# A macaron block on one core: a new schedule of side work, layernorm steps and the head's weight preparation

## The edit

All tables of the steady schedule get new entries. In the head the query weights are scaled by ScalarE head by head instead of by GpSimd at once, the projection weights are turned after the first layernorm's turns, the weight load is split in two, the low parts of the later weights are made in the first slot, and there are more products that only keep TensorE busy (`keep_warm`). In both ends VectorE alone squares the second halves, which it shared with GpSimd, and its steps stand in another order. Cut to its core:

```diff
 TBEAT = [
     [1, 2, 2, 5, 5],
-    [1, 1, 3, 3, 5], [1, 1, 4, 5, 5], [1, 2, 4, 5, 5], [1, 2, 2, 5, 5], [0, 2, 3, 4, 5], [1, 1, 4, 5, 5], [1, 1, 3, 3, 5],
+    [1, 1, 3, 5, 5], [1, 1, 4, 4, 5], [0, 1, 3, 4, 5], [1, 2, 3, 3, 5], [0, 2, 2, 3, 4], [1, 3, 4, 5, 5], [0, 1, 4, 4, 5],
 ]
-ACCBEAT = [7, 6, 6, 6, 6, 6, 11, 11]
+ACCBEAT = [7, 6, 8, 8, 11, 7, 11, 8]
 PEORDER = [
-    ["DTA", "TDA", "TAD", "DTA", "ADT", "TAD"],
+    ["ADT", "ATD", "ATD", "ATD", "TAD", "ATD"],
...
 ACTORDER = [
-    ["STE", "STE", "SET", "TES", "TES", "SET"],
+    ["ETS", "STE", "STE", "SET", "ETS", "STE"],
...
 SIDE = [
-    (0, 0, "q", 0, 0), (0, 1, "k", 0, 0), (0, 2, "v", 0, 0), (0, 4, "pv", 0, 0), (0, 4, "v", 1, 0),
+    (0, 0, "q", 0, 0), (0, 1, "k", 0, 0), (0, 2, "v", 0, 0), (0, 4, "v", 1, 0), (0, 4, "pv", 0, 0),
     (0, 5, "t1", 0, 1),
-    (1, 0, "q", 0, 0), (1, 1, "k", 0, 0), (1, 2, "fc1", 0, 1), (1, 4, "fc1", 1, 1), (1, 4, "pv", 0, 0),
+    (1, 0, "q", 0, 0), (1, 2, "fc1", 0, 1), (1, 2, "k", 0, 0), (1, 4, "pv", 0, 0), (1, 5, "fc1", 1, 1),
     (1, 5, "fc1", 2, 1),
-    (2, 0, "fc1", 3, 1), (2, 0, "k", 0, 0), (2, 1, "ot", 0, -1), (2, 2, "y1", 0, 1), (2, 3, "q", 0, 0),
-    (2, 4, "y1", 1, 1), (2, 4, "pv", 0, 0), (2, 5, "v", 0, 0), (2, 5, "t3", 0, -1),
-    (3, 0, "q", 0, 0), (3, 1, "k", 0, 0), (3, 3, "v", 1, 0), (3, 4, "pv", 0, 0), (3, 5, "fc3", 0, -1),
+    (2, 0, "fc1", 3, 1), (2, 0, "q", 0, 0), (2, 1, "ot", 0, -1), (2, 2, "y1", 0, 1), (2, 2, "k", 0, 0),
+    (2, 3, "v", 0, 0), (2, 4, "pv", 0, 0), (2, 5, "y1", 1, 1),
+    (3, 0, "q", 0, 0), (3, 1, "t3", 0, -1), (3, 2, "k", 0, 0), (3, 4, "v", 1, 0), (3, 4, "pv", 0, 0),
+    (3, 5, "fc3", 0, -1),
...
     (6, 4, "t2", 0, 1),
-    (7, 0, "q", 0, 1), (7, 1, "v", 0, 0), (7, 2, "k", 0, 1), (7, 3, "pv", 0, 0), (7, 4, "v", 1, 0),
+    (7, 0, "v", 0, 0), (7, 0, "q", 0, 1), (7, 3, "k", 0, 1), (7, 4, "pv", 0, 0), (7, 4, "v", 1, 0),
 ]
-SPIKE1 = [(2, 4), (3, 4), (4, 2), (5, 0), (6, 0), (6, 1)]
-SPIKE3 = [(6, 4), (7, 1), (7, 3), (8, 4), (9, 2), (9, 4)]
-LN1 = dict(stats=(0, 0), aggregate=(0, 3), rstd=(0, 3), normalise=(0, 4))
-LN2 = dict(stats=(6, 1), aggregate=(6, 2), rstd=(6, 2), normalise=(6, 4))
-LN3 = dict(stats=(2, 2), aggregate=(2, 4), rstd=(2, 4), normalise=(2, 4))
+SPIKE1 = [(3, 4), (4, 1), (4, 3), (4, 3), (4, 4), (5, 4)]
+SPIKE3 = [(6, 4), (7, 3), (8, 3), (8, 4), (9, 2), (9, 4)]
+LN1 = dict(stats=(0, 0), aggregate=(0, 2), rstd=(0, 3), normalise=(0, 4))
+LN2 = dict(stats=(5, 4), aggregate=(6, 1), rstd=(6, 4), normalise=(6, 4))
+LN3 = dict(stats=(2, 2), aggregate=(2, 3), rstd=(2, 4), normalise=(2, 4))
...
# VectorE, both ends: the squares of the second half, all here now
-                for n in range(spike_ops):
-                    spike_step(w, b, n, 0)
-                    if n in (1, 3):
-                        square_part(n)
+                spike_step(w, b, 0, 0)
+                square_part(0)
+                spike_step(w, b, 1, 0)
+                for i in range(1, FC):
+                    square_part(i)
+                for n in range(2, spike_ops):
+                    spike_step(w, b, n, 0)
+                spike_step(w, b, 0, 1)
                 finish(0)
-                between()
-                for n in range(spike_ops):
+                for n in range(1, spike_ops):
                     spike_step(w, b, n, 1)
+                    if n - 1 < len(between):
+                        between[n - 1]()
                 finish(1)
...
# VectorE, first slot
+            def later_weights(k):
+                others = slice(2 * P, INNER)
+                if k == 2:
+                    weights_low(0, wq_hi, wq_lo, others, (s_wq_hi, 2), s_wrest)
+                elif k == 4:
+                    weights_low(1, wk_hi, wk_lo, others, (s_wk_hi, 1), s_wrest)
...
# VectorE, head
                 norm2_stats(1)
+                norm2_aggregate(1)
                 norm2_normalise(0)
-                norm2_aggregate(1)
-                weights_low(0, wq_hi, wq_lo, others, (s_wq_hi, 2), s_wrest)
                 norm2_normalise(1)
-                weights_low(1, wk_hi, wk_lo, others, (s_wk_hi, 1), s_wrest)
+                weights_low(0, wq_hi, wq_lo, second_pair, (s_wq_hi, 2), s_wsecond)
+                weights_low(1, wk_hi, wk_lo, second_pair, (s_wk_hi, 1), s_wsecond)
...
# ScalarE, head
-                act.wait_ge(s_wT, 2)
-                act.copy(wproj[:, :, :].rearrange("p t c -> p (t c)"), score_bank[1][:, :]).then_inc(s_wproj_out, 1)
...
+            def scale_queries(first, end):
+                for h in range(first, end):
+                    cols = slice(h * DH, (h + 1) * DH)
+                    ins = act.mul(w_raw[:, cols], w_raw[:, cols], -SCALE / SLOPES[h])
+                ins.then_inc(s_scaled, 1)
...
# GpSimd, head
-                for h in range(HEADS):
-                    ins = pool.memset(query_scale[:, h * DH:(h + 1) * DH], -SCALE / SLOPES[h])
-                ins.then_inc(s_scale, 1)
...
-                pool.tensor_tensor(w_raw[:, 0:INNER], w_raw[:, 0:INNER], query_scale, ALU.mult).then_inc(s_scaled, 1)
-                square_second(1, 0)
```

More of the change, by code:

```diff
@@ L66 @@
     [1, 2, 2, 5, 5],
[L67 to L73, removed]
+    [1, 1, 3, 5, 5],
+    [1, 1, 4, 4, 5],
+    [0, 1, 3, 4, 5],
+    [1, 2, 3, 3, 5],
+    [0, 2, 2, 3, 4],
+    [1, 3, 4, 5, 5],
+    [0, 1, 4, 4, 5],
 ]
-ACCBEAT = [7, 6, 6, 6, 6, 6, 11, 11]
+ACCBEAT = [7, 6, 8, 8, 11, 7, 11, 8]
 OUTEV = (2, 1)
 PEORDER = [
-    ["DTA", "TDA", "TAD", "DTA", "ADT", "TAD"],
[L79 to L85, removed]
+    ["ADT", "ATD", "ATD", "ATD", "TAD", "ATD"],
+    ["ADT", "DAT", "TDA", "TDA", "DTA", "TDA"],
+    ["ADT", "TAD", "TAD", "ATD", "TAD", "TAD"],
+    ["ATD", "ADT", "ADT", "DTA", "TDA", "DAT"],
+    ["DAT", "ATD", "ATD", "ATD", "ADT", "TDA"],
+    ["TAD", "DAT", "ATD", "DAT", "TDA", "ADT"],
+    ["TAD", "DTA", "ADT", "TAD", "ATD", "ATD"],
+    ["TAD", "DAT", "ADT", "DTA", "TAD", "ATD"],
 ]
 ACTORDER = [
-    ["STE", "STE", "SET", "TES", "TES", "SET"],
[L89 to L95, removed]
+    ["ETS", "STE", "STE", "SET", "ETS", "STE"],
+    ["STE", "STE", "STE", "STE", "TES", "SET"],
+    ["STE", "STE", "SET", "STE", "TES", "SET"],
+    ["STE", "SET", "SET", "SET", "SET", "SET"],
+    ["SET", "SET", "STE", "SET", "ETS", "STE"],
+    ["STE", "STE", "STE", "SET", "EST", "TSE"],
+    ["ETS", "STE", "ETS", "SET", "EST", "STE"],
+    ["TES", "STE", "TES", "SET", "STE", "STE"],
 ]
@@ L210, in weights_twice @@
             return (("qk".index(kind) * 2 + low) * 2 + h) * P
-        w_raw = prob[:, :, :, :].rearrange("p a h n -> p (a h n)")[:, 0:3 * INNER]
-        wo_raw = prob[:, :, :, :].rearrange("p a h n -> p (a h n)")[:, 3 * INNER:4 * INNER]
+        w_raw = prob[:, 1, :, :].rearrange("p h n -> p (h n)")[:, 0:2 * INNER]
+        wv_raw = prob[:, 0, :, :].rearrange("p h n -> p (h n)")[:, 0:INNER]
+        wo_raw = probT[:, 2:4, :].rearrange("p t n -> p (t n)")
         fc_raw, proj_raw = probT[:, 0, :], probT[:, 1, :]
-        query_scale = probT[:, 2:4, :].rearrange("p t n -> p (t n)")
-        s_wfc, s_wproj, s_wqkv, s_wo, s_stored = (sem(n) for n in ("s_wfc", "s_wproj", "s_wqkv", "s_wo", "s_stored"))
+        s_wfc, s_wproj, s_wqkv, s_wv, s_wo, s_stored = (
+            sem(n) for n in ("s_wfc", "s_wproj", "s_wqkv", "s_wv", "s_wo", "s_stored"))
         s_keys = [[sem(f"s_keys_{n}{h}") for h in range(2)] for n in ("even", "odd")]
@@ L239, in macaron_kernel @@
                                                                "stats2", "mv2", "ve2", "rstd2")}
-        s_scale, s_scaled, s_wrest, s_square = sem("s_scale"), sem("s_scaled"), sem("s_wrest"), sem("s_square")
+        s_scaled, s_wsecond, s_wrest = sem("s_scaled"), sem("s_wsecond"), sem("s_wrest")
         s_wq_hi, s_wk_hi, s_wv_hi = sem("s_wq_hi"), sem("s_wk_hi"), sem("s_wv_hi")
@@ L423, in _ @@
             sp.dma_start(proj_raw, w_proj).then_inc(s_wproj, 16)
-            sp.dma_start(w_raw, w_qkv).then_inc(s_wqkv, 16)
+            sp.dma_start(w_raw, w_qkv[:, 0:2 * INNER]).then_inc(s_wqkv, 16)
+            sp.dma_start(wv_raw, w_qkv[:, 2 * INNER:3 * INNER]).then_inc(s_wv, 16)
             sp.dma_start(bias[:, :], b_out.rearrange("(a c) -> a c", a=1).to_broadcast([P, C])).then_inc(s_wo, 16)
@@ L503, in qk_tile @@
                     pe.wait_ge(s_xhi[2], b + 1)
+                if (b, p) == (0, 2):
+                    pe.wait_ge(s_wrest, 2)
                 hi, lo, done = (wq_hi, wq_lo, s_q) if kind == "q" else (wk_hi, wk_lo, s_k)
@@ L609, in slot, with block_by_halves @@
                         between(k)
-            def block_by_halves(w, b, made):
+            def block_by_halves(w, b, made, between=None):
                 e = 0 if w == 1 else 1
@@ L636, in y_half @@
                             pe.wait_ge(first["hid"], e * FC + i + 1)
-                        elif i % 2 == 0:
-                            pe.wait_ge(s_hid[w], b * FC + i + 2)
                         else:
-                            pe.wait_ge(s_square, e * FC // 2 + i // 2 + 1)
```

(91 more changed lines are left out.)

## The program it belongs to

```python
def ffn(x):                       # W_fc 512x128, W_proj 128x512
    h = square(relu(x @ W_fc.T))
    y = h @ W_proj.T
    # five steps: mem = 0.9*mem + y - (mem > 1);  spk = mem_new > 1
    return sum(spks) / 5

def attn(x):                      # 16 heads of 64, causal, with a slope per head
    q, k, v = split(x @ w_qkv)
    sim = (q * SCALE) @ k.T - abs(i - j) * slopes      # masked above the diagonal
    return softmax(sim) @ v @ w_out + b_out

x = x + 0.5 * ffn(layernorm(x))
x = x + attn(layernorm(x))
x = x + 0.5 * ffn(layernorm(x))
```

## Baseline

| what | value |
|---|---|
| median of 3 runs | 1597.48 us (1597.27 to 1598.37) |
| the profiled execution: its time, its span | 1597.41 us, 1595.6 us |
| busy in the span: PE, ACT, DVE, POOL | 97%, 82%, 69%, 59% |
| PE busy in 645 to 742 us | 96.13 of 97.00 us |
| granted PE clock, mean; in 10 to 20 us; in 20 to 30 us | 0.996; 0.83; 0.72 |

### Profiler output for the unedited kernel

How to read it: one execution, slowest core, us unless ns; L and a number is a source line. 1 busy time by engine, 2 the same in 40 slices (tenths; PEclk the granted TensorE clock), 3 DMA queues, 4 the chain that set the end, 5 groups by cost and what they waited for, 6 DMA issues and landing times.

```text
span 1595.6 us, 33728 instructions
## 1 busy us (share of the span) xinstructions
PE 1553.5 (97%) x10359; PEld 1249.6 (78%) x10359; DVE 1107.8 (69%) x4085; ACT 1303.9 (82%) x3481; POOL 941.0 (59%) x1276
## 2 busy tenths in 40 slices
PE   7899999999999999999999999999999999999997
PEld 6777877788787878778788787877878787787776
DVE  6576676776767767676676767767676776766745
ACT  4888888888888888888888888888888888888884
POOL 4656556666555666556566556666555665565553
PEclk8999999999999999999999999999999999999999
DMA  3544554444545444544445544454454445444440
GB/s 93 113 101 99 109 108 107 99 102 101 115 97 114 103 97 103 116 100 103 103 101 110 113 101 100 102 107 103 105 117 97 91 103 120 94 106 106 103 107 20
DMA packets 80049, 163.09 MB, mean 102 GB/s; under 512 B 12800, under 2 KB 30848, under 8 KB 79744
## 3 DMA queue, kind: packets, MB, share of 16 engines
q1 hardware_dynamic: 79872, 160.94, 46.8%
HBM read 6.88 MB, written 4.19 MB: 7 GB/s over the span
## 4 chain that ended last, share of the span: by engine, by line
PE 87%; DVE 8%; issue 2%; POOL 1%; ACT 1%; DMA 0%; DVEq 0%; SPq 0%; ACTq 0%; POOLq 0%
PE bank L480 16%; PE bank L494 14%; PE bank L466 11%; PE bank L467 10%; PE bank L446 7%; PE bank L450 7%; PE bank L447 7%; PE bank L539 7%; DVE xn L820 3%; PE bank L549 2%; PE bank L552 2%; PE bank L550 2%; PE bank L522 2%; DVE negsc L787 1%; POOL rstd L1335 1%
## 5 line engine op out<-in xcount | busy, mean ns | idle before, releaser
L1315 POOL TENSOR_TENSOR prob<-prob,rsum 128x512 f32<-128x512 f32 (+3 forms) x1024 | 749.4, 747 | 505.8 <-DVE rsum L796 501.9
L1126 ACT ACTIVATE prob<-negsc,negmax 128x512 f32<-128x512 f32 (+3 forms) x1024 | 574.5, 563 | 154.2 <-DVE negmax L787 150.2
L787 DVE CUSTOM_DVE_ANT_0 negsc<-bank,dist 128x512 f32<-128x512 f32 (+3 forms) x1024 | 468.1, 476 | 0.1
L796 DVE RECIPROCAL rsum<-sums 128x1 f32<-128x1 f32 (+1 forms) x768 | 123.6, 161 | 413.9 <-PE bank L467 399.9
L1137 ACT COPY probT<-bank 128x512 f32<-128x512 f32 x635 | 349.0, 585 | 27.4 <-PE bank L480 23.1
L466 PE MATMUL bank<-keys,queries 128*128 128x256 f32 (+2 forms) x1024 | 348.4, 351 | 0.2 <-issue 0.2
L480 PE MATMUL bank<-ident,prob 128*128 128x128 f32 x2540 | 347.5, 272 | 0.1
L467 PE MATMUL bank<-keys,queries 128*128 128x256 f32 (+2 forms) x1024 | 319.7, 324 | 0.0
L480 PEld LDWEIGHTS bank<-ident,prob 128*128 128x128 f32 x2540 | 296.6, 140 | 22.6 <-POOL prob L1315 0.5
L494 PE MATMUL bank<-probT,vals 128*64 128x512 f32 x2032 | 301.5, 439 | 2.4 <-DVE queries L906 2.4
L494 PEld LDWEIGHTS bank<-probT,vals 128*64 128x64 f32 x2032 | 134.5, 136 | 161.6 <-issue 124.1
(11 more groups left out here) (145 smaller groups left out, 2233.7 us busy)
## 6 DMA issues: line engine op xcount, KB each, us to landing
queries<-queries SPq DMA_DIRECT2D x381, 256.0 KB, 2.9
keys<-k_lo SPq DMA_DIRECT2D x254, 128.0 KB, 2.9
keys<-keys SPq DMA_DIRECT2D x127, 128.0 KB, 3.1
x_in<-in_L_attn_x_dram SPq DMA_DIRECT2D x16, 256.0 KB, 3.0
out_dram<-x SPq DMA_DIRECT2D x15, 256.0 KB, 3.6
prob<-in_L_attn_w_qkv_dram SPq DMA_DIRECT2D x1, 1536.0 KB, 8.6
prob<-in_L_attn_w_out_dram SPq DMA_DIRECT2D x1, 512.0 KB, 9.9
probT<-in_L_ffn_W_fc_dram SPq DMA_DIRECT2D x1, 256.0 KB, 3.3
```

Of the source, the lines that this page charges most:

```text
L787: ins = dve.tensor_tensor_reduce(negsc[:, k % 3, col:col + WIDTH[i]], src, dist[:, N - WIDTH[i]:N], SLOPES[2 * p + h], MASKED, ALU.add, AL ...
L796: dve.reciprocal(rsum[:, p % 2, cols], sums[:, p % 2, cols]).then_inc(s_rsum, 1)
L1126: ins = act.activation(prob[:, p % 2, h, PCOL[i]:PCOL[i] + WIDTH[i]], negsc[:, k % 3, col:col + WIDTH[i]], ACT.Exp, bias=negmax[:, p % 2, ...
L1315: ins = pool.tensor_tensor(pr, pr, rsum[:, p % 2, seg:seg + 1].to_broadcast([P, WIDTH[i]]), ALU.mult)
```

## Expected

TensorE was taken to bound the kernel through the batches; net 8 to 9 us there, 2 plus 1 in the head, perhaps 1 lost in the first slot, 0.5 in the tail: about 11 to 12 us less, 1586 us, range 1572 to 1602.

## Measured

New time over old: 0.982, so faster.

The kernel takes 1568.78 us (1568.44 to 1571.02) where the one before, measured beside it, takes 1597.78: a ratio of 0.982, with an interval of 0.9807 to 0.9834. That is 29.0 us less; the forecast was 11 to 12 us less. The profiled execution took 1571.02 us, the longest of its four, with a span of 1569.2; two of its batches are about 1 us longer than the rest, so the two traces differ by 26.4 us only. From the page of the kernel after: the span, the busy time of all engines, and the chain's shares by engine.

What follows compares the result with a forecast made beforehand.

Steps and rivals of the forecast that it cites:

- The first step, idle time: Between the two ends: TensorE's named waits sum to 14.0 us in 1400 us, and most of them go.
- the first layernorm's earlier aggregate: In the batches: first layernorm's statistics aggregated one beat before GpSimd's reciprocal root; part of winning most of 14.0 us.
- the third block's later turn: In the batches: the turn comes two beats after its normalisation instead of one; part of winning most of 14.0 us.
- a change of bank: In the batches: the pair product that held the first turn's bank takes the other; part of winning most of 14.0 us.
- new waits on other tiles will take back part: net 8 to 9 us: In the batches: reshuffled side work brings new waits, leaving 8 to 9 us of the 14.0 us idle time.
- stalls too short to show as idle: Between the ends: named beside the idle time as the only other thing to win, with no size given.
- The ends: Head and tail: 2 us from GpSimd's scaling going, 1 from earlier first products, 0.5 in the tail; first slot may cost 1.
- 3 us less in the head: Head: 2 us less as GpSimd's scaling of 2.62 us goes away, 1 us more from earlier first products.
- 1 us of it lost in the first slot: First slot: the subtraction of 1.06 us moves there, twice, where it may cost 1 us.
- 0.5 in the tail: Tail: two squares that ran between spike steps at 0.75 and 0.35 us come sooner, 0.5 us less.
- The way to the other side: Batches: second root beside normalisation and turn, spike steps bunched; VectorE late, 1 us more in 16 batches, about 1604; slower 0.21.

## Afterwards

### Why the prediction was wrong in size

The direction was right; 1586 us were forecast, with a range from 1572 to 1602, and 1568.78 were measured. With the new tables alone the kernel took 1573.45 us, 24.2 less than the kernel before; with the new ends alone 1592.60, 5.0 less.

**The main cause.** In the old schedule VectorE aggregated each layernorm's statistics in the very beat in which GpSimd was to take their reciprocal root. GpSimd, in order, stood still for the aggregate (79.6 us between 100 and 1500 us), and its probability products piled up. In the first and the second layernorm they ran beside VectorE's next normalising steps, which took 2.4 to 2.5 us instead of 1.1 to 1.4 in the kernel after. TensorE then waited twice a batch: for the block of the second layernorm, and, before the first layernorm's turn, for a bank that VectorE emptied behind the stretched steps. With aggregate and root a beat apart in all three layernorms and nothing else changed, the kernel took 1581.55 us, 16.3 less. With all new tables but aggregate and root back in one beat, it took 1585.02, so 11.3 of the 24.2 us were lost again. The rest of the 24.2 us, 8 by the one run and 13 by the other, comes from the other entries of the new tables and was not taken apart. That the steps stretch beside the products the runs show; why is argued. The Trainium skill (SBUF — State Buffer, "SBUF: two separate sides") says that GpSimd and a VectorE instruction with two inputs in SBUF, or in a mode that uses two ports, share a pair of ports as an exclusive lock, so that the one that starts second is blocked for the other's whole instruction. The trace agrees in size, with single steps of 0.33 us alone and up to 1.08 us beside GpSimd's products, which take 0.83 us for 128x384; the lock itself no run here shows.

**The first step, idle time: right in kind, wrong in its lever.** The forecast counted 14.0 us of visible waits between the ends, 11.6 for normalised blocks and 2.4 for a bank. It expected most of them to go through the first layernorm's earlier aggregate, the third block's later turn and a change of bank. The 11.6 us stand before the second layernorm's turn: with its root alone one beat later the kernel took 1587.99 us, 9.6 less. The 2.4 us stand before the first layernorm's turn, and it is this one that the earlier aggregate helps. The value tile put before the pair product, which is the change of bank alone, cost 8.6 us. The third block's turn had not waited; it comes three beats after its normalisation now, not two as the forecast has it.

**The step that failed: "new waits on other tiles will take back part: net 8 to 9 us", and with it the 14.0 us as all there was to win.** Nothing that recurs was taken back: TensorE's waits in 100 to 1500 us after the change sum to 4.2 us, and none comes each batch. The new tables gained 24.2 us, more than all the idle time that the waits showed: a batch fell by 1.51 us, of which 0.87 showed as idle. The forecast named stalls too short to show as idle and gave them no price. Counted from start to start of the products, the two waits cost 0.77 and 0.33 us a batch, 1.1 together and so about 16 us in 15 batches: a product's modelled end covers the first part of the wait behind it. The other 0.4 us a batch are spread over many steps and were not taken apart; some 3 us came in the first batch.

**The ends: half of what they gave, and other terms.** Forecast were 3 us less in the head, 1 us of it lost in the first slot, and 0.5 in the tail: 2.5. (With the 8 to 9 us between the ends that makes 10.5 to 11.5 us, not 11 to 12.) With the new ends alone the kernel took 5.0 us less; the end of the program gave 0.7 of it, and the first scores came 6.9 us earlier. In the trace of the whole change they come 7.2 us earlier. Of these, 4.1 are there at the first turn of the second layernorm's block (24.86 us before, 20.80 after). Up to there, among other things, the squares no longer run beside GpSimd's scaling (1.50 us for four, 3.62 before). The 3.1 us behind it fall where the kernel before has 6.8 us at the lower clock and two subtractions in VectorE's way (1.06 and 1.08 us); how they divide was not tried. The lower clock before that, 0.83 in 10 to 20 us, cost nothing that shows: five other kernels with the old head were granted 1.00 there, and their first scores came at 33.3 to 34.2 us, where it was 33.6. With the new ends alone 3.1 us were lost in the first batch, not 1: there TensorE was busy for 3.96 of 7.00 us, and then ran 6.8 us at the lower clock, which the new head does not save but moves behind the first scores. With the two subtractions taken out of the first slot again and put at the end of the head, the first batch got 1.5 us shorter and the head 3.5 us longer (1570.94 us in all); what the lower clock costs there was not held apart.

**The way to the other side, that the second root in the beat of its normalisation would make VectorE late,** did not occur: that root waits for nothing (its aggregate is three beats older), and the second layernorm's steps take 1.4 us in the kernel after. What the forecast took for the risk, this root's later place, was worth 9.6 us in the old order.

### What to carry to other kernels

Look at the waits of the engine that feeds the feeder: TensorE's wait named VectorE, VectorE was slow because GpSimd ran beside it, and GpSimd was late for a wait of its own (79.6 us in 1400), which costs nothing where it stands. On an engine that works in order, put a small step that needs another engine's result at least one beat behind that result; in the old order here that alone was worth 16.3 us. Where waits recur on an engine that stands as almost always busy, count them from start to start of its instructions: idle time shows only a part.

### What the runs showed that was not expected

- VectorE and GpSimd both pay when they meet. Beside GpSimd's subtractions of 128x1024 VectorE's two subtractions of 128x768 took 2.18 and 3.10 us, against 0.95 and 1.29 us in the first slot; of GpSimd's own the second took 3.07 us, against 2.40 in the kernel after. In the first slot it is GpSimd's root of 128x4 that is stretched, to 1.86 us beside the subtraction of 0.95, where it takes 1.01 us elsewhere.
- Exchanging two neighbouring entries of the side table, which moves no work between engines, cost 8.6 us: both take the other bank, and so the other predecessor.
- With the new ends the granted clock stayed at its higher level until the end of the head, and then fell once, for about 6.8 us, in each of the three such kernels: from 36.3 us on in the kernel after, from 29.8 us with the later weights in the head. In all seven kernels with the old head it fell for 6.8 us from 24.0 to 25.9 us on.
